# Rows normalised inside the attention stage, and the local layers' set-up moved to the heads of the engines' programs

## The chip, the core and the metric

The kernel runs on one core of one Trainium2 chip. The metric is the device time of one execution in microseconds (us), the median of the runs of a kernel. A profile is one further execution, with a record of every instruction on TensorE (PE), VectorE (DVE), ScalarE (ACT), GpSimd (POOL) and SyncE (SP), and of the transfers that their queues issue. An engine runs its program in order, and waits where the program says that a semaphore must have a value.

## The reference, cut to what matters

Four layers run one after the other on X, 16 sequences of 256 rows of 128 numbers, each on layer-normalised rows and with a residual addition: a state-space scan, a mixture of experts, a full attention of 16 heads, and a block of six layers with windowed attention and a gated feed-forward. This case touches the seam between the last two:

```python
def _layernorm(x, axis=-1, eps=1e-05):
    m = jnp.mean(x, axis=axis, keepdims=True)
    v = jnp.var(x, axis=axis, keepdims=True)
    return (x - m) / jnp.sqrt(v + eps)
# the seam, in words of the layers
x = x + attention(_layernorm(x))       # per sequence: softmax(q k^T + bias) v, projected
y = _layernorm(x)                      # the rows that the six local layers start from
x = x + local_layers(y)                # the un-normalised x is added at the end
```

## The kernel before, in words

X lies in SBUF the whole time, as 32 tiles of 128 rows; a sequence is two tiles. Each layer is a function that opens blocks; a block gives each engine a program of its own, and ends when all engines have ended theirs.

**`full_attention` (L913).** The programs are written out by hand in 18 rounds, b = 0 to 17, of 16 steps h. In round b, TensorE makes the scores of sequence b (`score`), the turned scores of sequence b - 1 (`score_turned`, whose last two heads come in steps 0 and 1 of the next round), and the output of sequence b - 2. VectorE takes the row maxima of each score (`highest`, L1066, one in every step), and in step 10 adds the projected output and the bias to the rows of sequence b - 2 (`add_out`, L1096 and L1099, semaphore `x_ready`). There are two score banks, so `score` of a step waits for the maximum of two steps before. GpSimd cuts q and k of a sequence into three bf16 parts (`parts`); SyncE copies them into the stacks that the scores read (`stack`: 6 small copies, L994 and L995, a wait until they have landed, then 8 larger copies, L1001 and L1003). There are three stacks, so `stack(b)` may begin only when the turned scores of sequence b - 3 are all made:

```python
need(sp, t_made, H * (b - STACKS + 1))
```

The last turned score of sequence b - 3 is made in step 1 of round b - 1. So `stack(b)` runs in round b - 1.

**`normalise_all` (L2288).** Between attention and the local layers it takes mean and variance of all 32 tiles (`layernorm_stats`, L115 to L140, in a block of its own), stores the whole of X to DRAM in one transfer (L2299; the final addition reads it back), waits until that has landed, and normalises the 32 tiles in place (L2308).

**`local_layers` (L1381 on).** A first block sets up constants: SyncE loads bias rows, rotary tables, scales and masks; VectorE cuts the bias rows into three bf16 terms (L1521 to L1526), makes the twelve table products (L1532, L1537), casts the mask and the identity; GpSimd clears 13 buffers (L1549 to L1558). The terms go to DRAM and back into `b1` and `b2`. The block ends when all of that is done. A second block holds the six layers as 96 items (layer by sequence): there SyncE first loads the layer's weights (`load_qkv`, L1602; `load_later`), then the rows of the first item (`attention_rows`, L1627 to L1629), and VectorE's first work is `rotate` (L2074, L2076). In that block a step of TensorE, ScalarE, VectorE and GpSimd stands in a fixed order written by hand.

Of the kernel before, what the change touches and what calls it, by code (L numbers as in the profile page):

```python
# [10 lines left out]
P = 128  # L11
# [901 lines left out]
def full_attention(nc, X, ident, w_q, b_q, w_k, b_k, w_v, b_v, w_o, b_o, table):  # L913
# [10 lines left out]
    with ExitStack() as ctx:  # L924
# [26 lines left out]
        rden, on, oT = sb("rden", [P, TPS, HALF]), sb("on", [P, TPS, H, D]), sb("oT", [P, SEQ])  # L951
        ps_x, ps_q, ps_o, ps_w = ps("ps_x"), ps("ps_q"), ps("ps_o"), ps("ps_w")
# [11 lines left out]
        out_made, out_added, x_ready = sem("out_made"), sem("out_added"), sem("x_ready")  # L964
        LOADS = 16 * 10
# [6 lines left out]
        with nc.Block() as block:  # L972
            @block.sync
            def _(sp):
# [30 lines left out]
                for b in range(SEQS):  # L1005
                    stack(b)
# [3 lines left out]
            def _(pool):  # L1010
# [22 lines left out]
                for b in range(SEQS):  # L1033
                    parts(b)

            @block.vector
            def _(dve):
# [63 lines left out]

                dve.wait_ge(loaded, LOADS)
# [46 lines left out]
                dve.wait_ge(x_ready, SEQS)  # L1149
# [231 lines left out]
def local_layers(nc, X, ident, w_qkv, q_scale, k_scale, w_o, ln_g, ln_b, w_1, b_1, w_2, b_2, rotary, masks):  # L1381
# [12 lines left out]
    with ExitStack() as ctx:  # L1394
# [47 lines left out]
        setup, tables, zeroed = sem("setup"), sem("tables"), sem("zeroed")  # L1442
# [19 lines left out]
        with ExitStack() as inner:  # L1462
            base = oT[:, 0:TPS, :].rearrange("p t (k e) -> p t k e", k=4)
            scale = V[0][:, :, 0:LAYERS * D].rearrange("p x (l e) -> p x l e", l=LAYERS)
            maskf = xn[:, :, :].rearrange("p t (a e) -> p (t a) e", a=2)
            raw = inner.enter_context(nc.sbuf_tensor("l_raw", [P, 39], F32))
            part = inner.enter_context(nc.sbuf_tensor("l_part", [P, 3, 39], BF16))
            terms = nc.dram_tensor("terms", [3, LAYERS * 2 * FF + LAYERS * P], BF16).ap()
            PARTS = 3 + 8 + 2
            ZEROED = 5 + 8  # L1470
            N1, N2 = LAYERS * 2 * FF, LAYERS * P
            ROWS1, COLS1, COLS2 = N1 // 33, 33, N2 // P
            assert ROWS1 * COLS1 == N1 and COLS1 + COLS2 == 39
            with nc.Block() as block:
                @block.sync
                def _(sp):
                    sp.wait_ge(zeroed, 1)
                    sp.dma_start(raw[0:ROWS1, 0:COLS1], b_1.rearrange("l n -> (l n)").rearrange("(p f) -> p f", f=COLS1)
                                 ).then_inc(biases, 16)
                    sp.dma_start(raw[:, COLS1:], b_2.rearrange("l n -> (l n)").rearrange("(p f) -> p f", f=COLS2)  # L1480
                                 ).then_inc(biases, 16)
                    n = 0
                    for dst, src in (
                            (base[:, :, :, :], rotary.rearrange("(t p) k e -> p t k e", p=P)),
                            (scale[:, 0, :, :], q_scale.rearrange("(a l) e -> a l e", a=1).to_broadcast([P, LAYERS, D])),
                            (scale[:, 1, :, :], k_scale.rearrange("(a l) e -> a l e", a=1).to_broadcast([P, LAYERS, D]))):
                        sp.dma_start(dst, src).then_inc(setup, 16)
                        n += 1

                    inside = lambda k: masks[0:WIN, P:P + 2 * WIN].rearrange("p (a e) -> p a e", a=1).to_broadcast([WIN, k, 2 * WIN])  # L1490
                    for r in range(4):
                        rows = slice(WIN * r, WIN * r + WIN)
                        if r < 2:
                            sp.dma_start(maskf[rows, 0, 0:WIN], masks[0:WIN, P - WIN:P]).then_inc(setup, 16)
                            sp.dma_start(maskf[rows, 0, WIN:], masks[0:WIN, 0:WIN]).then_inc(setup, 16)
                            sp.dma_start(maskf[rows, 1:4, :], inside(3)).then_inc(setup, 16)
                            n += 3
                        else:
                            sp.dma_start(maskf[rows, :, :], inside(4)).then_inc(setup, 16)
                            n += 1  # L1500
                    with nc.allow_non_contiguous_dma(reason="small"):
                        sp.dma_start(gain[:, :], ln_g.rearrange("l c -> c l")).then_inc(setup, 16)
                        sp.dma_start(offset[:, :], ln_b.rearrange("l c -> c l")).then_inc(setup, 16)
                    assert n + 2 == PARTS
                    sp.wait_ge(split, 5)
                    for k in range(3):
                        sp.dma_start(terms[k, 0:N1].rearrange("(p f) -> p f", f=COLS1), part[0:ROWS1, k, 0:COLS1]
                                     ).then_inc(parts_out, 16)
                        sp.dma_start(terms[k, N1:].rearrange("(p f) -> p f", f=COLS2), part[:, k, COLS1:]
                                     ).then_inc(parts_out, 16)  # L1510
                    sp.wait_ge(parts_out, 16 * 6)
                    sp.wait_ge(zeroed, ZEROED)
                    sp.dma_start(b1[0:3, :, :].rearrange("p l n -> p (l n)"), terms[:, 0:N1]).then_inc(biases, 16)
                    sp.dma_start(b2[0:3, :, :].rearrange("p l n -> p (l n)"), terms[:, N1:]).then_inc(biases, 16)
                    sp.wait_ge(biases, 16 * 4)
                    sp.wait_ge(setup, 16 * PARTS)

                @block.vector
                def _(dve):
                    dve.wait_ge(biases, 16 * 2)  # L1520
                    nc.vector.tensor_copy(part[:, 0, :], raw[:, :]).then_inc(split, 1)  # L1521
                    for k in range(2):
                        dve.wait_ge(split, 2 * k + 1)
                        nc.vector.tensor_tensor(raw[:, :], raw[:, :], part[:, k, :], ALU.subtract).then_inc(split, 1)
                        dve.wait_ge(split, 2 * k + 2)
                        nc.vector.tensor_copy(part[:, k + 1, :], raw[:, :]).then_inc(split, 1)  # L1526
                    dve.wait_ge(setup, 16 * PARTS)
                    for x in range(2):
                        for t in range(TPS):
                            fac = lambda k: base[:, t, 2 * x + k, :].unsqueeze(1).to_broadcast([P, LAYERS, D])  # L1530
                            by = 8.0 if x == 0 else 1.0
                            nc.vector.scalar_tensor_tensor(out=own[x][:, :, t, :], in0=scale[:, x, :, :], scalar=by, in1=fac(0),  # L1532
                                                           op0=ALU.mult, op1=ALU.mult).then_inc(tables, 1)

                            for hf in range(2):
                                lo, hi = slice(hf * D // 2, (hf + 1) * D // 2), slice((1 - hf) * D // 2, (2 - hf) * D // 2)
                                nc.vector.scalar_tensor_tensor(out=cross[x][:, :, t, lo], in0=scale[:, x, :, hi], scalar=by,  # L1537
                                                               in1=fac(1)[:, :, lo], op0=ALU.mult, op1=ALU.mult
                                                               ).then_inc(tables, 1)
                    nc.vector.tensor_copy(maskb[:, :, :], maskf[:, :, :]).then_inc(tables, 1)  # L1540
                    nc.vector.tensor_copy(identb[:, :], ident[:, :]).then_inc(tables, 1)
                    nc.vector.memset(xf[0:1, 0, D:], 0.0).then_inc(tables, 1)
                    nc.vector.memset(xs[0:1, 0, D:], 0.0).then_inc(tables, 1)
                    dve.wait_ge(tables, 6 * TPS + 4)
                    dve.sem_inc(x_ffn, SEQS)

                @block.gpsimd
                def _(pool):
                    nc.gpsimd.memset(raw[:, :], 0.0).then_inc(zeroed, 1)  # L1549
                    nc.gpsimd.memset(b1[:, :, :], 0.0).then_inc(zeroed, 1)  # L1550
                    nc.gpsimd.memset(b2[:, :, :], 0.0).then_inc(zeroed, 1)
                    nc.gpsimd.memset(ones[:, :], 1.0).then_inc(zeroed, 1)
                    nc.gpsimd.memset(half[:, :], -0.5).then_inc(zeroed, 1)
                    for i in range(2):
                        nc.gpsimd.memset(qz[i][:, :, :, :], 0.0).then_inc(zeroed, 1)
                        nc.gpsimd.memset(PTz[i][:, :, :, :], 0.0).then_inc(zeroed, 1)
# [869 lines left out]
```

## Time and profile before

| what | value |
|---|---|
| runs of the kernel (3) | median 5016.1 us, 5014.97 to 5018.5 us |
| the profiled execution, its own time | 5018.44 us |
| its span (first to last record) | 5016.5 us |
| TensorE, VectorE, ScalarE, GpSimd busy | 4480.6, 3639.1, 3302.5, 3573.0 us |

The span lies inside the execution's own time; 1.9 us are around it. Busy times are shares of stages with different limits, so they are read stage by stage. Attention runs from about 980 to 1381 us of the span, the local layers' items from 1448 to about 5000 us. The granted clock stands beside busy time in the views by stretch: 1.00 is 2.4 GHz and 0.50 is 1.2 GHz.

### The profile page before, as it was taken

How to read it: one execution, taken by the hardware profiler on the slowest of the kernel's cores; microseconds unless marked ns; L12 is line 12 of the kernel's file. 1: busy time of each engine (PE TensorE's matmuls, PEld its weight loads, DVE VectorE, ACT ScalarE, POOL GpSimd, SP SyncE). 2: the span in 40 equal slices, each digit the busy share in tenths (PEclk: the TensorE clock that was granted, in tenths of full speed). 3: DMA queues.
4: the chain of work that ended last, by engine and by line, in shares of the span. 5: the costliest groups of instructions: out<-in, count | busy, mean ns of one | idle time of the engine just before them, and what ended most of it. 6: DMA issues, size and time to landing. Idle time of an engine off the chain costs nothing. (4 is left out here: it accounts for less than half of the span.)

```text
span 5016.5 us, 122905 instructions
## 1 busy us (share of the span) xinstructions
PE 4480.6 (89%) x46344; PEld 3232.7 (64%) x46344; DVE 3639.1 (73%) x6997; ACT 3302.5 (66%) x6248; POOL 3573.0 (71%) x2862
## 2 busy tenths in 40 slices
PE   6677775679938999999999999999999999999996
PEld 4455554467716777677767777677776777677774
DVE  2688884466547777777777777787877777777774
ACT  2666552246616777777777777777777777777774
POOL 0566651121058898889888888889898989889892
PEclk8799997889969999999999999999999999999998
DMA  0000000033211111111111111111111111111111
GB/s 22 10 13 10 13 7 9 12 59 60 41 55 38 38 31 37 44 47 31 39 43 32 46 33 37 44 47 31 38 37 44 39 39 31 43 39 31 38 31 52
DMA packets 184909, 174.62 MB, mean 35 GB/s; under 512 B 127244, under 2 KB 167445, under 8 KB 173464
## 3 DMA queue, kind: packets, MB, share of 16 engines
q1 hardware_dynamic: 181272, 166.56, 14.0%
q8 instruction: 369, 6.05, 0.5%
q14 instruction: 196, 1.61, 0.1%
q10 hardware_dynamic: 3072, 0.40, 0.1%
HBM read 23.91 MB, written 4.22 MB: 6 GB/s over the span
## 5 line engine op out<-in xcount | busy, mean ns | idle before, releaser
L1737 PE MATMUL l_ps_w<-l_Wqkv,l_sT 128*128 128x512 f32 x2304 | 1205.5, 612 | 43.8 <-DVE l_t L2076 40.3
L2227 POOL TENSOR_TENSOR l_qk<-l_qk,l_t 128x512 f32<-128x512 f32 x768 | 972.9, 1272 | 346.7 <-DVE l_t L2076 346.5
L2238 POOL TENSOR_TENSOR l_rn<-l_n,l_half 128x16 f32<-128x16 f32 x384 | 1159.1, 3018 | 32.0
L2247 POOL TENSOR_TENSOR l_qk<-l_qk,l_rn 128x512 f32<-128x512 f32 x768 | 816.1, 1072 | 21.3
L1926 ACT ACTIVATE l_sq<-l_ps_w 128x512 f32<-128x512 f32 x768 | 460.7, 600 | 428.1 <-PE l_ps_w L1737 425.7
L2061 DVE TENSOR_REDUCE l_n<-l_sq 128x8 f32<-128x512 f32 x768 | 503.9, 677 | 22.2 <-ACT l_sq L1926 22.1
L2074 DVE TENSOR_TENSOR l_qk<-l_ps_w,l_ownq 128x512 f32<-128x512 f32 x384 | 263.5, 686 | 344.4 <-ACT l_sq L1926 343.5
L1747 PE MATMUL l_ps_t<-ident,l_qk 128*128 128x128 f32 x3072 | 478.2, 279 | 33.3 <-POOL l_qk L2247 16.2
L1737 PEld LDWEIGHTS l_ps_w<-l_Wqkv,l_sT 128*128 128x128 f32 x2304 | 380.2, 192 | 187.1 <-DVE l_t L2076 68.7
L1747 PEld LDWEIGHTS l_ps_t<-ident,l_qk 128*128 128x128 f32 x3072 | 344.9, 141 | 222.5 <-issue 117.8
L1763 PEld LDWEIGHTS l_ps_s<-l_kT,l_qz 128*64 128x64 f32 x12288 | 425.2, 139 | 29.7 <-issue 1.0
L1763 PE MATMUL l_ps_s<-l_kT,l_qz 128*64 128x64 f32 x12288 | 425.6, 223 | 0.0
L641 POOL TENSOR_TENSOR m_dBu<-m_Bs,m_du 128x512 f32<-128x512 f32 x256 | 324.5, 1276 | 129.9 <-ACT m_Bs L532 124.7
L1791 PEld LDWEIGHTS l_ps_o<-l_PTz,l_Vs 128*64 128x64 f32 x6144 | 310.2, 138 | 132.9 <-issue 131.9
L1791 PE MATMUL l_ps_o<-l_PTz,l_Vs 128*64 128x64 f32 x6144 | 393.5, 227 | 0.8 <-ACT l_oT L1973 0.8
L575 DVE TENSOR_TENSOR_SCAN m_hs<-m_ps_dA,m_dBu 128x512 f32<-128x512 f32 x256 | 312.8, 1222 | 92.4 <-POOL m_dBu L641 48.2
L1791 PE MATMUL l_ps_o<-l_PTz,l_V 128*64 128x64 f32 x6144 | 379.6, 223 | 0.0
L1806 PE MATMUL l_ps_o<-l_Wo,l_oT 128*128 128x128 f32 x3072 | 358.8, 275 | 0.0
L1806 PEld LDWEIGHTS l_ps_o<-l_Wo,l_oT 128*128 128x128 f32 x3072 | 350.6, 192 | 0.0
L2131 DVE BATCH_NORM_STATS2 l_stats<-l_xf 128x6 f32<-128x128 f32 x192 | 46.7, 285 | 372.9 <-DMA l_xf<-X 372.9
L1791 PEld LDWEIGHTS l_ps_o<-l_PTz,l_V 128*64 128x64 f32 x6144 | 311.5, 139 | 0.0
L1946 ACT COPY l_qz<-l_ps_t 64x512 f32<-64x512 f32 x384 | 221.2, 576 | 102.2 <-PE l_ps_t L1747 98.5
(289 smaller groups left out, 10182.3 us busy)
## 6 DMA issues: line engine op xcount, KB each, us to landing
l_Vs<-l_V SPq DMA_DIRECT2D x96, 768.0 KB, 5.3
l_Vs<-l_V SPq DMA_DIRECT2D x96, 128.0 KB, 5.3
l_Wqkv<-in_w_qkv_dram SPq DMA_DIRECT2D x12, 768.0 KB, 4.7
m_stack<-m_T SPq DMA_DIRECT2D x192, 32.0 KB, 1.9
a_qs<-a_qs SPq DMA_DIRECT2D x96, 64.0 KB
a_ks<-a_ks SPq DMA_DIRECT2D x32, 192.0 KB
l_xs<-X SPq DMA_DIRECT2D x96, 64.0 KB
l_xf<-X SPq DMA_DIRECT2D x96, 64.0 KB
```

What stands on the lines that cost most here:

```text
L575: nc.vector.tensor_tensor_scan(hs[k % 2][:, :, :].rearrange("p j l -> p (j l)"), ps_dA[k % 2][:, :], dBu[k % RING][:, :, :].rearrange("p j ...
L641: nc.gpsimd.tensor_tensor(dBu[k % RING][:, :, :], Bs[k % RING][:, :, :], du[g][:, :].unsqueeze(1).to_broadcast([P, NS, SEQ]), ALU.mult).th ...
L1737: nc.tensor.matmul(ps_w[j % 2][:, :], sT[:, t * P:t * P + P], Wqkv[:, c * CH:c * CH + CH], start=True, stop=True).then_inc(qkv_made, 1)
L1747: ins = nc.tensor.transpose(ps_t[:, x * P:x * P + P], qk[:, 4 * t + c, x * P:x * P + P], ident[:, :])
L1763: ins = nc.tensor.matmul(ps_s[g % 2][r:r + D, c0:c0 + 2 * WIN], qz[s][:, 2 * g + x, w, :], kT[s][:, 2 * g + x, w * WIN:w * WIN + 2 * WIN], ...
L1791: ins = nc.tensor.matmul(ps_o[D * hf:D * hf + D, c0:c0 + P].rearrange("p (e o q) -> p e o q", e=2, o=2)[:, :, odd, :], (V if odd else Vs)[ ...
L1806: ins = nc.tensor.matmul(ps_o[:, t * P:t * P + P], oT[:, j, t * P:t * P + P], Wo[:, half_l, j, :].rearrange("p a n -> p (a n)"), start=(j ...
L1926: nc.scalar.activation(sq[c % 2][:, :], ps_w[j % 2][:, :], ACT.Square).then_inc(sq_done, 1)
L2061: nc.vector.tensor_reduce(n2[:, t, HC * c:HC * c + HC], sq[c % 2][:, :].rearrange("p (h e) -> p h e", h=HC), AX_X, ALU.add).then_inc(n2_ma ...
L2227: nc.gpsimd.tensor_tensor(qk[:, 4 * t + c, :], qk[:, 4 * t + c, :], t2[c % 2][:, :], ALU.add).then_inc(roped, 1)
L2238: nc.gpsimd.tensor_tensor(rn[:, t, heads], n2[:, t, heads], half[:, :], ALU.pow).then_inc(powed, 1)
L2247: nc.gpsimd.tensor_tensor(v, v, rn[:, t, HC * c:HC * c + HC].unsqueeze(2).to_broadcast([P, HC, D]), ALU.mult).then_inc(scaled, 1)
```

## The change

Three functions change. `normalise_all` goes; `full_attention` takes over its work, sequence by sequence; the set-up block of `local_layers` goes, and its instructions stand at the heads of the second block's programs, with waits at the first use of what they make.

In attention, VectorE gets three pieces in the round that adds sequence b - 2: `moments` in step 11, `spread` in step 12, `norm_rows` in step 15. GpSimd gets the power (`inverse`), SyncE the store of one sequence's two tiles (`keep`).

```diff
+                def keep(b):
+                    sp.wait_ge(x_ready, b + 1)
+                    need(sp, stored, 16 * b)
+                    at = slice(b * TPS, b * TPS + TPS)
+                    sp.dma_start(store[:, at, :], X[:, at, :]).then_inc(stored, 16)
-                for b in range(SEQS):
-                    stack(b)
+                for b in range(SEQS + 4):
+                    if b < SEQS:
+                        stack(b)
+                    if b >= 4:
+                        keep(b - 4)
...
+                def inverse(b):
+                    pool.wait_ge(var_ready, b + 1)
+                    need(pool, x_normed, b)
+                    nc.gpsimd.tensor_tensor(scale[:, :], var[:, :], root[:, :], ALU.pow).then_inc(scale_ready, 1)
-                for b in range(SEQS):
-                    parts(b)
+                for b in range(SEQS + 4):
+                    if b < SEQS:
+                        parts(b)
+                    if b >= 4:
+                        inverse(b - 4)
...
+                def moments(b):
+                    dve.wait_ge(x_ready, b + 1)
+                    for t in range(TPS):
+                        nc.vector.bn_stats(stats[:, t, :], X[:, b * TPS + t, :]).then_inc(bn_done, 1)
+                def spread(b):
+                    dve.wait_ge(bn_done, TPS * (b + 1))
+                    for t in range(TPS):
+                        nc.vector.bn_aggr(mv[:, t, :], stats[:, t, :]).then_inc(aggr_done, 1)
+                    dve.wait_ge(aggr_done, TPS * (b + 1))
+                    nc.vector.tensor_scalar(var[:, :], mv[:, :, 1], EPS, None, ALU.add).then_inc(var_ready, 1)
+                def norm_rows(b):
+                    dve.wait_ge(scale_ready, b + 1)
+                    dve.wait_ge(stored, 16 * (b + 1))
+                    for t in range(TPS):
+                        at = b * TPS + t
+                        ins = nc.vector.tensor_scalar(X[:, at, :], X[:, at, :], mv[:, t, 0:1], scale[:, t:t + 1],
+                                                      ALU.subtract, ALU.mult)
+                    ins.then_inc(x_normed, 1)
...
+                            if h == 11:
+                                moments(b - 2)
+                            if h == 12:
+                                spread(b - 2)
+                            if h == 15:
+                                norm_rows(b - 2)
-                dve.wait_ge(x_ready, SEQS)
+                dve.wait_ge(x_normed, SEQS)
```

In the local layers SyncE's program now begins so (`constants` are the rotary, scale and mask transfers, `bias_rows` the bias rows, gain and offset, `bias_terms` the way of the terms to DRAM and back):

```diff
+                attention_rows(0, 0)
                 load_qkv(0, 0)
+                constants()
                 load_qkv(0, 1)
+                bias_rows()
                 load_later(0)
+                bias_terms()
```

VectorE's head clears the two edge rows and frees `attention_rows`, then casts the identity, makes the table products, casts the mask and cuts the bias rows, and then enters its items. GpSimd's head clears the same 13 buffers in another order, the large bias buffer last. TensorE waits for tables and clears ahead of its first windowed scores, ScalarE ahead of its first value copy.

On SyncE, in attention, where the stack of a round ends and that of the next begins (`a_qs` and `a_ks` are the stacks, `a_QK` the parts), there stood before:

```order
L1001 DMA a_qs<-a_qs 8x4096 x4
L1003 DMA a_ks<-a_ks 24x4096
L1001 DMA a_qs<-a_qs 8x4096 x2
L1003 DMA a_ks<-a_ks 24x4096
L994 DMA a_qs<-a_QK 8x16x256
```

and now, from the fifth stack on:

```order
L1005 DMA a_qs<-a_qs 8x4096 x4
L1007 DMA a_ks<-a_ks 24x4096
L1005 DMA a_qs<-a_qs 8x4096 x2
L1007 DMA a_ks<-a_ks 24x4096
L1013 DMA store<-X 128x256
L998 DMA a_qs<-a_QK 8x16x256
```

One store stands behind each of the last 12 of the 16 stacks; the first, behind stack 4, is that of sequence 0. Four more follow the last stack's own without a stack between them.

On VectorE, from step 10 of a round to step 2 of the next (`a_nmax` the maxima, `a_ps_s` the score banks, `X` the rows), there stood before:

```order
L1096 TENSOR_TENSOR X<-X,a_ps_w 128x256
L1099 TENSOR_TENSOR X<-X,a_bo 128x256
L1066 TENSOR_REDUCE a_nmax<-a_ps_s 128x2 x2
L1074 TENSOR_TENSOR a_mf<-a_ps_x,a_mb 16x128
L1066 TENSOR_REDUCE a_nmax<-a_ps_s 128x2
L1079 TENSOR_TENSOR a_mb<-a_mf,a_mb 16x128
L1066 TENSOR_REDUCE a_nmax<-a_ps_s 128x2
L1087 RECIPROCAL a_rden<-a_ps_w 128x16
L1089 TENSOR_TENSOR a_on<-a_ps_w,a_rden 128x2x64
L1066 TENSOR_REDUCE a_nmax<-a_ps_s 128x2 x4
```

and now, from `moments` on:

```order
L1128 BN_STATS a_rowstats<-X 128x6 x2
L1089 TENSOR_REDUCE a_nmax<-a_ps_s 128x2
L1097 TENSOR_TENSOR a_mf<-a_ps_x,a_mb 16x128
L1133 BN_AGGR a_mv<-a_rowstats 128x2 x2
L1135 TENSOR_SCALAR a_rowvar<-a_mv 128x2
L1089 TENSOR_REDUCE a_nmax<-a_ps_s 128x2
L1102 TENSOR_TENSOR a_mb<-a_mf,a_mb 16x128
L1089 TENSOR_REDUCE a_nmax<-a_ps_s 128x2
L1110 RECIPROCAL a_rden<-a_ps_w 128x16
L1112 TENSOR_TENSOR a_on<-a_ps_w,a_rden 128x2x64
L1089 TENSOR_REDUCE a_nmax<-a_ps_s 128x2
L1142 TENSOR_SCALAR X<-X,a_mv,a_scale 128x128 x2
```

Seven instructions come in a round. The last two, which normalise a sequence's rows, stand ahead of the maxima of the next round's first scores, in the round in which the rows got their last addition.

On VectorE at the local layers' begin (`l_raw` and `l_part` the bias rows and their terms, `l_xn` holds the mask) the casts stood first, in the set-up block:

```order
L1521 CAST l_part<-l_raw 128x39
L1524 TENSOR_TENSOR l_raw<-l_raw,l_part 128x39
L1526 CAST l_part<-l_raw 128x39
L1532 SCALAR_TENSOR_TENSOR l_ownq<-l_V,l_oT 128x6x64
L1537 SCALAR_TENSOR_TENSOR l_crossq<-l_V,l_oT 128x6x32 x2
```

and now they stand last in VectorE's head:

```order
L2248 SCALAR_TENSOR_TENSOR l_crossk<-l_V,l_oT 128x6x32 x2
L2252 CAST l_maskb<-l_xn 128x256
L2254 CAST l_part<-l_raw 128x39
L2257 TENSOR_TENSOR l_raw<-l_raw,l_part 128x39
L2259 CAST l_part<-l_raw 128x39
```

The five instructions on the bias rows moved behind the table products and the mask; the items follow them.

## Rows read from the trace of the kernel before

**Rows 1.** Busy time in a round of attention and in the stretch after it
```profile
core 0: us, PE busy (x) PEld busy (x) DVE busy (x) ACT busy (x) POOL busy (x), PEclk, DMA share, GB/s
1101.00:1122.00 21.00, 20.58 (x255) 16.46 (x253) 14.12 (x32) 12.88 (x29) 3.60 (x5) 1.00 0.37 58
...
1381.00:1448.00 67.00, 0.00 (x0) 0.00 (x0) 28.81 (x92) 0.00 (x0) 21.30 (x15) 0.50 0.28 86
```

**Rows 2.** The order of time on VectorE around round 3's end (start, us, instruction, idle)
```profile
1102.49 0.43 DVE L1099 TENSOR_TENSOR X<-X,a_bo 128x256 f32<-128x256 f32 x1
...
1107.33 0.68 DVE L1066 TENSOR_REDUCE a_nmax<-a_ps_s 128x2 f32<-128x512 f32 x1
...
1108.90 1.48 DVE L1066 TENSOR_REDUCE a_nmax<-a_ps_s 128x2 f32<-128x512 f32 x2 [0.90 <-PE a_ps_s L1279]
```

**Rows 3.** The order of time on TensorE, third score of the next round
```profile
1109.99 0.27 PE L1279 MATMUL a_ps_s<-a_ks,a_qs 72*128 72x256 bf16 x1
```

**Rows 4.** The order of time on SyncE's queue, end of one stack, then the next
```profile
1102.33 0.74 SPq L1003 DMA_DIRECT2D a_ks<-a_ks  x1
...
1110.08 0.65 SPq L994 DMA_DIRECT2D a_qs<-a_QK  x1
...
1123.44 0.73 SPq L1003 DMA_DIRECT2D a_ks<-a_ks  x1
```

**Rows 5.** The order of time on GpSimd, the last of a sequence's parts
```profile
1101.15 1.16 POOL L1031 TENSOR_TENSOR a_QK<-a_QKf,a_QK 128x512 bf16<-128x512 f32 x1
```

**Rows 6.** Transfers by line: size of one, us from issue to landing
```profile
a_qs<-a_mb ACTq DMA_DIRECT2D x96, 4.0 KB, 2.3
...
l_Wqkv<-in_w_qkv_dram SPq DMA_DIRECT2D x12, 768.0 KB, 4.7
```

**Rows 7.** Busy time and DMA share behind the last copy of a stack
```profile
1124.00:1126.00 2.00, 2.00 (x31) 1.49 (x24) 1.29 (x4) 1.08 (x3) 0.00 (x0) 1.00 0.79 98
...
1126.00:1128.00 2.00, 2.00 (x27) 1.89 (x25) 1.66 (x5) 0.92 (x3) 0.00 (x0) 1.00 0.41 82
```

**Rows 8.** The order of time on TensorE, where attention's first scores begin
```profile
1025.47 0.37 PE L1279 MATMUL a_ps_s<-a_ks,a_qs 72*128 72x256 bf16 x1 [17.55 <-DMA a_ks<-a_ks]
```

**Rows 9.** Busy time at either granted clock, first rounds of attention
```profile
1026.00:1035.00 9.00, 8.82 (x46) 6.08 (x45) 6.06 (x11) 0.37 (x1) 0.00 (x0) 0.50 0.41 59
...
1042.00:1052.00 10.00, 8.73 (x58) 6.83 (x57) 5.04 (x10) 3.77 (x7) 0.00 (x0) 0.50 0.42 71
...
1047.00:1051.00 4.00, 4.00 (x29) 3.34 (x27) 1.97 (x5) 1.86 (x5) 0.00 (x0) 0.50 0.53 84
...
1057.00:1061.00 4.00, 4.00 (x59) 3.16 (x53) 2.84 (x6) 2.78 (x7) 3.39 (x4) 1.00 0.02 4
```

**Rows 10.** Instructions of single lines, local layers: ns min/median/max
```profile
L2131 DVE BATCH_NORM_STATS2 l_stats<-l_xf x192: 274/286/296, 1552.2 to 4981.2; 128x6 f32<-128x128 f32 x192
...
L2145 DVE TENSOR_SCALAR l_xn<-l_xf,l_mv,l_rstd x192: 333/341/1283, 1558.6 to 4983.1; 128x128 f32<-128x128 f32 x192
...
L2255 POOL TENSOR_TENSOR l_rstd<-l_var,l_half x96: 693/697/1143, 1557.5 to 4982.1; 128x2 f32<-128x2 f32 x96
```

**Rows 11.** The order of time on VectorE, from attention's end to the local layers
```profile
1380.32 0.42 DVE L1099 TENSOR_TENSOR X<-X,a_bo 128x256 f32<-128x256 f32 x1
1382.23 1.92 DVE L115 BATCH_NORM_STATS2 stats_n<-X  x8 [1.49 <-PEq L42]
...
1419.79 3.41 DVE L1526 CAST l_part<-l_raw 128x39 bf16<-128x39 f32 x1
...
1452.03 0.69 DVE L2074 TENSOR_TENSOR l_qk<-l_ps_w,l_ownq 128x512 f32<-128x512 f32 x1 [21.97 <-ACT l_sq L1926]
```

**Rows 12.** The order of time on GpSimd, set-up of the local layers (13 clears)
```profile
1415.19 0.13 POOL L1549 MEMSET l_raw<- 128x39 f32 x1 [17.86 <-POOLq L2296]
...
1419.65 3.51 POOL L1555 MEMSET l_qz<- 128x4096 f32 x1
...
1429.92 1.01 POOL L1558 MEMSET l_Vs<- 32x1024 f32 x1
```

More of the change, by code:

```diff
@@ L1460, in local_layers @@
         SHIFTV = 16 * 2
[L1462 to L1556, printed above, removed]
-                        nc.gpsimd.memset(kT[i][:, :, 0:WIN], 0.0).then_inc(zeroed, 1)
-                        nc.gpsimd.memset(Vs[i][0:WIN, 0, :], 0.0).then_inc(zeroed, 1)
-                    pool.wait_ge(zeroed, ZEROED)
@@ L1561, in local_layers @@
+        assert ROWS1 * COLS1 == N1 and COLS1 + COLS2 == 39
         T_BANK = ((6, 1), ("x", 0), (7, 1), (0, 0), (1, 0), (2, 0), (3, 0), (4, 0), (5, 0))
@@ new lines, in bias_rows @@
+                def bias_rows():
+                    sp.wait_ge(zeroed, 1)
+                    sp.dma_start(raw[0:ROWS1, 0:COLS1], b_1.rearrange("l n -> (l n)").rearrange("(p f) -> p f", f=COLS1)
+                                 ).then_inc(biases, 16)
+                    sp.dma_start(raw[:, COLS1:], b_2.rearrange("l n -> (l n)").rearrange("(p f) -> p f", f=COLS2)
+                                 ).then_inc(biases, 16)
+                    with nc.allow_non_contiguous_dma(reason="small"):
+                        sp.dma_start(gain[:, :], ln_g.rearrange("l c -> c l")).then_inc(gains_in, 16)
+                        sp.dma_start(offset[:, :], ln_b.rearrange("l c -> c l")).then_inc(gains_in, 16)
@@ new lines, in bias_terms @@
+                def bias_terms():
+                    sp.wait_ge(split, 5)
+                    for k in range(3):
+                        sp.dma_start(terms[k, 0:N1].rearrange("(p f) -> p f", f=COLS1), part[0:ROWS1, k, 0:COLS1]
+                                     ).then_inc(parts_out, 16)
+                        sp.dma_start(terms[k, N1:].rearrange("(p f) -> p f", f=COLS2), part[:, k, COLS1:]
+                                     ).then_inc(parts_out, 16)
+                    sp.wait_ge(parts_out, 16 * 6)
+                    sp.wait_ge(zeroed, ZEROED)
+                    sp.dma_start(b1[0:3, :, :].rearrange("p l n -> p (l n)"), terms[:, 0:N1]).then_inc(biases, 16)
+                    sp.dma_start(b2[0:3, :, :].rearrange("p l n -> p (l n)"), terms[:, N1:]).then_inc(biases, 16)
@@ L1657, in turn @@
                     next_qkv(l, k - 1, 0)
-                    attention_rows(i, (k) % SEQS)
+                    if not isinstance(i, int) or i > 0:
+                        attention_rows(i, (k) % SEQS)
                     ff_rows(i - 3, (k - 3) % SEQS)
@@ L1752, in scores @@
                             return
+                        if isinstance(n, int) and n == 0 and g == 0:
+                            pe.wait_ge(tables, TABLES)
+                            pe.wait_ge(zeroed, ZEROED)
                         if g % 2 == 0:
@@ L1822, in hidden @@
                             return
+                        if isinstance(n, int) and n == 0 and t == 0 and k == 0:
+                            pe.wait_ge(zeroed, ZEROED)
+                            pe.wait_ge(biases, 16 * 4)
                         if t == 0 and k == 0:
@@ L1978, in ff_input @@
                             return
+                        if isinstance(n, int) and n == 0:
+                            act.wait_ge(gains_in, 16 * 2)
                         act.wait_ge(ft_made, n + 1)
@@ L2282, in turn @@
                     a.scale(0, 0)
+                nc.gpsimd.memset(raw[:, :], 0.0).then_inc(zeroed, 1)
+                nc.gpsimd.memset(half[:, :], -0.5).then_inc(zeroed, 1)
+                for i in range(2):
+                    nc.gpsimd.memset(kT[i][:, :, 0:WIN], 0.0).then_inc(zeroed, 1)
+                    nc.gpsimd.memset(PTz[i][:, :, :, :], 0.0).then_inc(zeroed, 1)
+                    nc.gpsimd.memset(Vs[i][0:WIN, 0, :], 0.0).then_inc(zeroed, 1)
+                    nc.gpsimd.memset(qz[i][:, :, :, :], 0.0).then_inc(zeroed, 1)
+                nc.gpsimd.memset(ones[:, :], 1.0).then_inc(zeroed, 1)
+                nc.gpsimd.memset(b2[:, :, :], 0.0).then_inc(zeroed, 1)
+                nc.gpsimd.memset(b1[:, :, :], 0.0).then_inc(zeroed, 1)
+                pool.wait_ge(zeroed, ZEROED)
                 items(pool, steps, turn)
         sem.clear()
-def normalise_all(nc, X, store):
-    with ExitStack() as ctx:
-        mean = ctx.enter_context(nc.sbuf_tensor("n_mean", [P, TILES], F32))
-        rstd = ctx.enter_context(nc.sbuf_tensor("n_rstd", [P, TILES], F32))
-        stored = ctx.enter_context(nc.semaphore("n_stored"))
-        normed = ctx.enter_context(nc.semaphore("n_normed"))
-        layernorm_stats(nc, X, mean, rstd, "n")
-        with nc.Block() as block:
-            @block.sync
-            def _(sp):
-                sp.dma_start(store, X[:, :, :]).then_inc(stored, 16)
-            @block.vector
-            def _(dve):
-                dve.wait_ge(stored, 16)
-                with dve.Fori(0, TILES // 8) as r:
-                    for k in range(8):
-                        t = bass.ds(8 * r + k, 1)
-                        row = X[:, t, :].rearrange("p a c -> p (a c)")
-                        nc.vector.tensor_scalar(row, row, mean[:, t], rstd[:, t],
-                                                ALU.subtract, ALU.mult).then_inc(normed, 1)
-                dve.wait_ge(normed, TILES)
 def add_and_store(nc, X, store, out):
```

69 lines of the change are left out of this document (65 added, 4 removed).

## The prediction

> **What bounds the kernel now.** I read the view by stretches first. In a round of attention TensorE is busy 20.58 of 21 us at the granted clock of 1.00, VectorE only 14.12 [rows 1]: attention runs at TensorE's pace, and a little more work on VectorE has room. In the 67 us behind attention no matmul runs at all [rows 1]. The order of time on VectorE then gives the ends of that seam: the last addition ends at 1380.32 + 0.42 = 1380.74, the first work of the local layers begins at 1452.03 [rows 11], so 71.3 us lie between. Two questions follow: what is left of the 71.3 us, and what the pieces moved into attention cost there.
>
> For the second I read, in round 3, VectorE, SyncE and GpSimd side by side. Sequence 1 gets its last addition at 1102.49 + 0.43 = 1102.92, and the maximum of step 15 ends at 1107.33 + 0.68 = 1108.01 [rows 2]. GpSimd has the parts of sequence 5 ready at 1102.31 [rows 5]. Yet SyncE, idle since 1103.07, begins to copy them only at 1110.08, and ends the stack at 1123.44 + 0.73 = 1124.17 [rows 4]. The 7 us of idleness are the wait for a free stack: its condition is met by step 1 of the next round. The reader is to see that the stack copied after the end of round 3 is that of sequence 5.
>
> **Attention: a wait across SyncE's queue.** `norm_rows` of sequence 1 stands in round 3, step 15, and waits until its rows are stored. The store of sequence 1 stands behind the stack of sequence 5 in SyncE's program. That stack begins only in the next round, 1110.08 - 1108.01 = 2.07 us after VectorE has come to `norm_rows` [rows 2, 4], and takes 1124.17 - 1110.08 = 14.09 us. No circle closes: the two scores and turned scores of steps 0 and 1 that free the stack need only maxima taken before `norm_rows`. But behind it on VectorE are queued the maxima of the next round; two score banks let TensorE go on for steps 0 and 1, and the score of step 2 then waits. TensorE and ScalarE stop with VectorE. The path of each such round:
>
> - From `norm_rows` to the begin of the stack 2.07 us, the stack 14.09.
> - From the last copy's issue to the store's landing: no row of before shows a transfer of 128 KB from SBUF behind a stack. The smallest transfer of attention, 4 KB, needs 2.3 us to land [rows 6]; that is the lower end. The transfer engines are still busy with the copies for 3.9 us behind the last issue (share 0.79, then 0.41 up to 1128.0) [rows 7]; if the store comes wholly behind that, 3.9 + 2.3 = 6.2 us. I take 4.2, nearer to the end of the copies, because most of the store's own landing can run beside them.
> - The Trainium skill (DMA: Bandwidth & Descriptors, section Queues, rings and completion order) says that a completion count lands only after every earlier write of the same transfer engine. By that the store cannot land before the copies have drained, and the 2.3 us are out; with 2.3 the sum would be 12 x 1.9 = 23 us lower. The shares of rows 7 show the engines busy that long, not whose semaphore waits.
> - `norm_rows` itself, two of 0.341 us [rows 10], with the wait 0.7. Then the first maximum, 0.7, and TensorE's step 2 begins: 0.8.
> - Off this comes what lay there before: step 2's score began at 1109.99, so 1.98 us behind 1108.01 [rows 2, 3].
> - TensorE's clock. It has then been idle some 20 us. Where attention begins it had been idle for 17.55 us [rows 8], and worked for the 9 us of 1026 to 1035 at 0.50, the lower level (1.2 GHz), and again for the 10 us of 1042 to 1052 [rows 9]. In four full us it makes 29 matmul records at 0.50 and 59 at 1.00 [rows 9], and a round is at TensorE's pace, so 10 us at the lower level lose 10 x (1 - 29/59) = 5.1. I take 5.0; the 9 us give 4.6.
> - The Trainium skill (TensorE: Matmul & The Clock Gate, section HAM oscillation — how this bites in real kernels) has a loop in which each pass waits for a transfer and therefore starts slow each time. It would put the 5.0 into every one of the rounds; if attention's steady rounds kept their level the sum would be 60 us lower. The two restarts of rows 9 agree with the page; no steady round of before has such a wait.
>
> Sum of one: 2.07 + 14.09 + 4.2 + 0.7 + 0.8 - 1.98 + 5.0 = 24.9 us. It comes 12 times: the stores of sequences 0 to 11 stand behind stacks 4 to 15. The last four have no stack ahead of them, and are issued when the rows are added; there step 15 lies 1108.01 - 1102.92 = 5.1 us behind, enough for the 2.3 us of a landing. 12 x 24.9 = 299 us.
>
> The other five new instructions of a round (two `moments` at 0.286 us [rows 10], two `spread`, one addition) lie beside TensorE's work; VectorE has 7 us free in a round. GpSimd's power (0.697) is done before step 15. Cost nothing, at most 0.8 us where the maximum of the next step comes late.
>
> **The seam.** Behind the last addition now come the store of one sequence (3.3 us, between the 2.3 of 4 KB and the 4.7 of a 768 KB load [rows 6]) with statistics and power beside it, `norm_rows` 0.7, and the end of the block, 1.5 us as before [rows 11]: 5.5 us. The whole-X statistics, store and normalising go.
>
> Then VectorE's head decides when `rotate` begins. GpSimd's 13 clears take from 1415.19 to 1429.92 + 1.01, 15.7 us [rows 12]; now the long one comes last. A cast of VectorE waits for a clear under way: the cast of 1419.79 lasted 3.41 us and ended at 1423.20, where the clear of 1419.65 had ended at 1423.16 [rows 11, 12]. So mask and bias casts end behind the clears: 15.9, and five small pieces on the bias rows, some 2 us, give 18. The bounds: if these casts find a gap, 13; if the bias rows land late, behind two halves of the weights that need 4.7 us each [rows 6] and eleven issues, 23. The first rows and then the first half of the weights are two landings of 2.3 to 4.7 us one behind the other, with four issues: about 11 us, so the first product and its squares wait for VectorE, not it for them. `attention_rows` of the second item now stands behind `bias_terms`, which ends with eight issues and two landings behind VectorE's head, some 8 us; TensorE turns those rows only behind all twelve projections of the first item, each of which waits for a `rotate`. Nothing is late there.
>
> So `rotate` begins 5.5 + 18 = 23.5 us behind the last addition, not 71.3: 47.8 saved, with bounds of 43 and 53. Its place in the items is as before, so the gain stays.
>
> **The sum.** The profiled execution took 5018.4 us. 5018.4 + 299 - 48 = 5269. The median of the runs lies 2.3 us under it: 5267 us. Own range: with 2.3 us of landing and 4.6 of clock, 22.6 a round, 271, and a gain of 53: 5234. With 6.2, 5.1 and 0.8 for the other pieces, 27.8, 334, and a gain of 43: 5307.
>
> **Rivals.**
> - TensorE keeps or quickly regains the upper level. For it: it is wholly busy on both sides of the wait. Against: rows 8 and 9. Then 19.9 a round, 239, and 5018.4 + 239 - 48 - 2.3 = 5207.
> - It stays at the lower level for the whole round. A round takes 21.1 us, from last copy to last copy [rows 4], so from step 2 to the last maximum it is 21.1 - 1.98 = 19.1; at 29 records for 59 that would be 38.9: 19.8 lost instead of 5.0, 39.7 a round, 476, and 5018.4 + 476 - 48 - 2.3 = 5444. Against it: after 10 us the clock had risen both times.
> - The other side: the store gets out early. Should SyncE issue it in the idle 7 us between 1103.07 and 1110.08, it lands by 1106 to 1107.5, ahead of 1108.01, and no round waits; 5016.1 - 48 = 4968. It decides itself at step 15: landing before it costs nothing, after it everything. For it, only that the queue is idle there; against it, the order of the two rows on SyncE: the next thing in the queue is the stack.
> - The seam gives nothing, since the head of VectorE waits for weights and biases as long as the block did: 5315.
>
> **Chances.** The forecast 0.76; clock kept 0.11; clock lost for the round 0.05; store early 0.05; seam without gain 0.03. What a measurement of this kernel tells from no change is about 0.2%, 10 us. All but the early store are slower by far more: faster 0.05, the same 0.01, slower 0.94. The range reaches from the first rival to beyond the last: 5200 to 5325; the forecast's own is 5234 to 5307.
>
> **What would show it.** On VectorE, 12 waits of about 20 us ahead of L1142, ended by a transfer `store<-X`, none in the last four rounds; L1013 on SyncE behind the eighth copy of each stack; rounds of about 46 us; a granted clock of 0.50 behind each wait, and 1.00 later; about 24 us from the last L1122 to the first `rotate`, with casts at its end held by the last clear. I am wrong if the waits ahead of L1142 are short, or if the store is issued before the stack. The size is wrong if the store's landing or the stretch at 0.50 is.

## The result, and the profile after

The changed kernel takes 5247.0 us (median, 5240.4 to 5247.6) and the kernel before 5015.9 us in the runs beside it: a ratio of 1.0457, 95% interval 1.0439 to 1.0475. It is 4.6% slower, near the forecast of 5267 us and inside its range. The profiled execution took 5246.84 us, its span is 5245.1 us.

Of VectorE's `norm_rows`, by its line: shortest, median and longest duration in ns, then what VectorE waited for ahead of it (us in sum, times).

```profile
L1142 DVE TENSOR_SCALAR X<-X,a_mv,a_scale x32: 339/343/347, 1105.9 to 1658.5; 128x128 f32<-128x128 f32 x32
its engine sat idle before it (us, times) until:
  DMA store<-X: 260.2, 12
  POOL a_scale L1049: 0.9, 1
```

Twelve waits for a store, 260.2 / 12 = 21.68 us each; the other four sequences wait for none (the last of all waits 0.9 us for GpSimd's power). One round on VectorE, from the additions of sequence 0 to those of sequence 1 (start, us, instruction, idle before it and what ended it):

```profile
1078.79 0.42 DVE L1122 TENSOR_TENSOR X<-X,a_bo 128x256 f32<-128x256 f32 x1
...
1083.63 0.68 DVE L1089 TENSOR_REDUCE a_nmax<-a_ps_s 128x2 f32<-128x512 f32 x1
1105.86 0.60 DVE L1142 TENSOR_SCALAR X<-X,a_mv,a_scale 128x128 f32<-128x128 f32 x2 [21.55 <-DMA store<-X]
...
1122.44 0.43 DVE L1122 TENSOR_TENSOR X<-X,a_bo 128x256 f32<-128x256 f32 x1
...
1127.29 0.68 DVE L1089 TENSOR_REDUCE a_nmax<-a_ps_s 128x2 f32<-128x512 f32 x1
```

The maximum of step 15 (1083.63) ends, 21.55 us of idleness follow, then the two normalisations and the next round. In [rows 2] the maximum that stands behind step 15 comes after 0.90 us of idleness. SyncE's queue in the next round, from the first copy of its stack to the store:

```profile
1130.15 0.67 SPq L998 DMA_DIRECT2D a_qs<-a_QK  x1
...
1143.57 0.73 SPq L1007 DMA_DIRECT2D a_ks<-a_ks  x1
1144.41 1.02 SPq L1013 DMA_DIRECT2D store<-X  x1
```

and VectorE where that store has landed:

```profile
1149.65 0.60 DVE L1142 TENSOR_SCALAR X<-X,a_mv,a_scale 128x128 f32<-128x128 f32 x2 [21.68 <-DMA store<-X]
```

Step 15 ended at 1127.97, the stack began 2.18 us later, was issued in 14.15 us, its store stood at 1144.41 and VectorE went on 5.24 us behind that, at 1149.65: the chain that the prediction spelled out. The clock, in stretches across the first wait (length, busy us and instructions of each engine, granted clock, DMA share, GB/s):

```profile
core 0: us, PE busy (x) PEld busy (x) DVE busy (x) ACT busy (x) POOL busy (x), PEclk, DMA share, GB/s
1086.00:1090.00 4.00, 0.57 (x7) 0.26 (x5) 0.00 (x0) 1.04 (x3) 0.00 (x0) 1.00 0.25 50
1090.00:1092.00 2.00, 0.00 (x0) 0.00 (x0) 0.00 (x0) 0.00 (x0) 0.00 (x0) 0.69 0.62 78
1092.00:1106.00 14.00, 0.00 (x0) 0.00 (x0) 0.14 (x1) 0.00 (x0) 0.00 (x0) 0.50 0.43 69
1106.00:1110.00 4.00, 2.88 (x20) 2.34 (x20) 3.29 (x8) 0.60 (x1) 0.00 (x0) 0.50 0.02 4
1110.00:1112.00 2.00, 2.00 (x23) 0.89 (x22) 0.45 (x2) 0.93 (x3) 0.00 (x0) 0.69 0.00 0
1112.00:1127.00 15.00, 14.58 (x175) 12.17 (x172) 10.43 (x27) 8.59 (x19) 4.24 (x5) 1.00 0.01 2
```

TensorE's restart in the next round:

```profile
1107.12 0.39 PE L1329 MATMUL a_ps_s<-a_ks,a_qs 72*128 72x256 bf16 x1 [20.55 <-DVE a_nmax L1089]
```

The clock is at 1.00 at the begin of the wait, falls between 1090 and 1092, is at 0.50 for the rest of it and through TensorE's first 4 us of work, from 1107.12 into the stretch that ends at 1112, and at 1.00 from there on. All twelve waits show this; TensorE's work at 0.50 behind them lasts 4.1 to 5.5 us. The seam, on VectorE:

```profile
1655.92 0.42 DVE L1122 TENSOR_TENSOR X<-X,a_bo 128x256 f32<-128x256 f32 x1
...
1658.22 0.60 DVE L1142 TENSOR_SCALAR X<-X,a_mv,a_scale 128x128 f32<-128x128 f32 x2 [0.86 <-POOL a_scale L1049]
1660.39 0.11 DVE L2234 MEMSET l_xs<- 1x64 f32 x1 [1.57 <-PEq L42]
...
1671.92 0.56 DVE L2244 SCALAR_TENSOR_TENSOR l_ownq<-l_V,l_oT 128x384 f32<-128x384 f32 x1 [10.20 <-DMA l_V<-in_k_scale_dram]
...
1675.95 0.29 DVE L2252 CAST l_maskb<-l_xn 128x256 bf16<-128x256 f32 x1
1676.41 0.19 DVE L2254 CAST l_part<-l_raw 128x39 bf16<-128x39 f32 x1 [0.17 <-DMA l_raw<-in_l_b_dram]
...
1677.42 0.68 DVE L2092 TENSOR_TENSOR l_qk<-l_ps_w,l_ownq 128x512 f32<-128x512 f32 x1
```

Last addition to first `rotate`: 1677.42 - 1656.34 = 21.1 us where [rows 11] have 71.3. The long wait in it, 10.20 us, is for the key scales to land; from there VectorE works almost without a pause. The last clear of GpSimd ends at 1675.83, shortly before the mask's cast begins, which is therefore not held and takes 0.29 us:

```profile
1672.33 3.50 POOL L2338 MEMSET l_b<- 128x4092 bf16 x1
```

**The books.** The last additions of sequences 0 and 12 lie twelve periods apart:

```profile
1081.54 0.42 DVE L1099 TENSOR_TENSOR X<-X,a_bo 128x256 f32<-128x256 f32 x1
```

```profile
1331.88 0.42 DVE L1099 TENSOR_TENSOR X<-X,a_bo 128x256 f32<-128x256 f32 x1
```

```profile
1608.54 0.43 DVE L1122 TENSOR_TENSOR X<-X,a_bo 128x256 f32<-128x256 f32 x1
```

Before, (1331.88 - 1081.54) / 12 = 20.86 us a round; after, (1608.54 - 1078.79) / 12 = 44.15. So 23.3 us a round, 279.4 in all, are lost, and 50.2 gained at the seam. What is left of the 228.6 us between the spans is -2.8 ahead of the first of these additions, -1.1 in attention's last rounds, and +3.2 in the items of the local layers, 0.6 us less together, and not explained one by one.

### The profile page after: what moved, and what is told of

The parts are those of the page before. It is cut to its first block and busy times, and to the rows that moved or that the text cites. A ratio compares the mean times of both kernels' runs of the same rounds, so it can differ in the third digit from the quotient of the medians.

```text
span 5245.1 us, 122831 instructions
## 1 busy us (share of the span) xinstructions
PE 4507.7 (86%) x46344; PEld 3239.7 (62%) x46344; DVE 3636.6 (69%) x7038; ACT 3301.5 (63%) x6248; POOL 3580.6 (68%) x2877
## 5 line engine op out<-in xcount | busy, mean ns | idle before, releaser
L1237 ACT ACTIVATE a_PT<-a_ps_t 128x512 f32<-128x512 f32 x256 | 148.8, 597 | 375.7 <-PE a_ps_t L1347 371.8
L1329 PE MATMUL a_ps_s<-a_ks,a_qs 72*128 72x256 bf16 x512 | 151.6, 298 | 267.5 <-DVE a_nmax L1089 248.8
L1038 POOL CAST a_QK<-a_QKf 128x512 bf16<-128x512 f32 x16 | 10.8, 673 | 463.2 <-ACT a_QKf L1214 463.2
```

## The experiments

The theory: the whole loss is VectorE waiting, with TensorE and ScalarE behind it, for a store that stands behind another sequence's copies in SyncE's program; the seam's gain is untouched by it. Rivals: the added work or the traffic costs the time; the queue is slow whoever waits; the two halves of the seam are not independent. Each kernel was timed beside the kernel before, which took 5016.3 us beside lag3, lag3_late, heads_only and fill, and 5015.0 beside the others. A diff is against the changed kernel unless the text says otherwise.

**lag3: the store one stack earlier.**

```diff
-                for b in range(SEQS + 4):
+                for b in range(SEQS + 3):
                     if b < SEQS:
                         stack(b)
-                    if b >= 4:
-                        keep(b - 4)
+                    if b >= 3:
+                        keep(b - 3)
```

> One line moved: the store of sequence b - 3, not b - 4, stands behind stack(b), so that it is issued in the round that adds the sequence, about 1103.1 us in the example round. Theory (the cost is the wait across SyncE's queue): the 12 waits of 21.68 us ahead of L1142 shrink to 0 to 0.6 us each (a landing of 5.1 us behind 1103.1 is 1108.2, against 1108.0 where VectorE comes to it), TensorE never idles in a steady round, and the time is 4966 to 4980 us. Rival (the added instructions, or the traffic of the stores, cost the time in attention wherever the store stands): the rounds stay over 40 us and the time stays near 5230.

Measured: 4971.5 us, 0.9915 of before (0.9902 to 0.9929). The waits by line, and a round's stretch:

```profile
  DMA store<-X: 7.7, 11
```

```profile
1098.00:1119.00 21.00, 20.58 (x253) 16.29 (x251) 15.26 (x39) 12.67 (x29) 4.20 (x6) 1.00 0.40 62
```

7.7 us in 11 waits: ten of 0.3 to 0.7 us, about as expected, and one of 3.0, ahead of the rows of sequence 12, whose store stands behind the last stack. TensorE is busy 20.58 of 21.00 us at 1.00, as in [rows 1], with VectorE's 15.26 us for 14.12. One number in SyncE's program makes the difference of 276 us; the added instructions and the stores cost at most some 0.1 us a round (20.96 us for 20.86).

**lag3_late: no wait at all.** As lag3, and `norm_rows` in the next round.

```diff
-                            if h == 15:
-                                norm_rows(b - 2)
+                        if live(b - 3) and h == 7:
+                            norm_rows(b - 3)
+                norm_rows(SEQS - 1)
                 dve.wait_ge(x_normed, SEQS)
```

> As lag3, and the rows of a sequence are normalised in step 7 of the following round, the last after the loop. Theory: no wait ahead of L1142 at all in any round, 4966 us, at most 7 us under lag3 (12 times 0.6). Rival (what is left in lag3 beside the wait is VectorE's extra work): both take the same time, above 4975.

Measured: 4974.6 us, 0.9909 (0.9896 to 0.9923). No wait for a store is left, and the time is that of lag3 within the intervals; the gain of up to 7 us over lag3 that was expected did not come. In either kernel twelve rounds from the last additions of sequence 0 on take 20.96 us each, so lag3's short waits ahead of `norm_rows` cost nothing that shows.

**late10: the store as late as in the changed kernel, the waiting later.** `norm_rows(b - 3)` stands in step 10 of the next round.

```diff
-                            if h == 15:
-                                norm_rows(b - 2)
+                        if live(b - 3) and h == 10:
+                            norm_rows(b - 3)
+                norm_rows(SEQS - 1)
```

> The store stays where the changed kernel has it, behind stack(b + 4); only the waiting moves: the rows of sequence b - 3 are normalised in step 10 of the next round, the last sequence after the loop. Theory (the round pays what is left of the store's way when VectorE comes to it): landing at 21.68 us behind the place of the old wait, VectorE comes some 15.8 us behind it, so a wait of 5 to 6 us, of which TensorE has some 2 covered by its two banks: 4 to 6 us a round, with up to 1.5 of clock, so 4968 + 47 to 90 = 5015 to 5058 us. Rival (the rounds are long because the store and the copies stand in one queue, whoever waits): above 5200.

Measured: 5055.9 us, 1.0084 (1.0068 to 1.0099), at the upper end. The waits by line, then VectorE and TensorE behind the first of them, and the clock there:

```profile
  DMA store<-X: 67.7, 12
```

```profile
1102.47 0.60 DVE L1142 TENSOR_SCALAR X<-X,a_mv,a_scale 128x128 f32<-128x128 f32 x2 [5.47 <-DMA store<-X]
```

```profile
1103.73 0.40 PE L1330 MATMUL a_ps_s<-a_ks,a_qs 72*128 72x256 bf16 x1 [5.07 <-DVE a_nmax L1089]
```

```profile
1102.00:1104.00 2.00, 0.27 (x2) 0.21 (x3) 1.53 (x6) 0.00 (x0) 0.00 (x0) 0.50 0.01 4
1104.00:1106.00 2.00, 2.00 (x14) 1.87 (x13) 1.95 (x8) 0.85 (x2) 0.70 (x1) 0.50 0.00 0
1106.00:1108.00 2.00, 2.00 (x16) 1.63 (x14) 0.92 (x3) 0.14 (x2) 0.00 (x0) 0.50 0.02 4
1108.00:1110.00 2.00, 2.00 (x27) 1.17 (x26) 0.92 (x2) 1.14 (x3) 0.00 (x0) 0.91 0.01 2
```

The wait is what is left of the store's way, 67.7 / 12 = 5.64 us, as expected. That TensorE has 2 us of it covered was wrong: in the round shown it idles for 5.07 of 5.47 us, and its first 4 to 5 us of work are at 0.50, which by 29 records for 59 [rows 9] is another 2.3, an estimate. Against lag3_late a round costs (5055.9 - 4974.6) / 12 = 6.8 us, more than the wait itself. So it is the place of the waiter against the place of the store that counts, not the queue alone.

**ahead: the store between the small and the large copies.**

```diff
                     need(sp, stack_in, COPIES * b)
+                    if b >= 4:
+                        keep(b - 4)
                     for i in range(TERMS):
...
                     if b < SEQS:
                         stack(b)
-                    if b >= 4:
+                    else:
                         keep(b - 4)
```

> The changed kernel, with the store of sequence b - 4 issued inside stack(b), behind the wait for its six small copies and ahead of its eight large ones, some 7.9 us behind the stack's begin and not 14.15. Theory (the 5.35 us of landing in the changed kernel are the copies ahead of the store on the transfer engines, a store that finds them free lands in about 1.7 us as the last four do): a wait of 2.1 + 7.9 + 1.7 to 2.3 = 11.7 to 12.3 us, 9.4 to 10 less than 21.68, 12 times, so 5127 to 5135 us. Rival (a store of 128 KB lands in some 5.1 us wherever it stands, and the last four are the exception): a wait of 15.1 us, 5168 us.

Measured: 5127.7 us, 1.0227 (1.0211 to 1.0243), at the lower end of the theory's range. `norm_rows` by its line (it is L1144 here), and the store's landing from issue (shortest, median, longest), of the changed kernel and of this one:

```profile
  DMA store<-X: 143.1, 12
```

```profile
DMA to landing us min/median/max: 1.7/5.1/5.2
```

```profile
DMA to landing us min/median/max: 1.7/1.7/1.9
```

The wait is 143.1 / 12 = 11.93 us. The same 128 KB land in 1.7 us ahead of the eight large copies and in 5.1 behind them: 3.4 us of the landing are the copies ahead of it. The Trainium skill (DMA: Bandwidth & Descriptors, section Queues, rings and completion order) lets a completion count land only behind the earlier writes of its transfer engine; these two medians agree, though the runs show the store's time and not each engine's count.

**fill and fill91: TensorE kept at work in the wait.** 84 or 91 matmuls into a bank that nobody reads then.

```diff
+                def fill(b):
+                    pe.wait_ge(exp_done, H * (b - 1))
+                    for k in range(84):
+                        nc.tensor.matmul(ps_t[0][:, :], identb[:, :], nearb[:, 0, 0:4, :].rearrange("p h k -> p (h k)"),
+                                         start=True, stop=True, skip_group_check=True)
...
+                        if h == 2 and 3 <= b <= 14:
+                            fill(b)
                         if live(b):
                             score(b, h)
```

> The changed kernel with 84 more matmuls of TensorE ahead of the scores of step 2 in each of the 12 rounds that wait, into a bank that nobody reads then; they keep TensorE at work for some 18 us of the 21.7 us wait and change no result. Theory (part of a round's cost is the clock at 0.50 for about 4.5 us behind the wait): the granted clock stays 1.00 across the wait, the 22.1 us from norm_rows to the last maximum fall to about 20.5, and the time falls by 12 times 1.6, 19 us, to 5228. By the prediction's 5.0 a round it would fall by 60, to 5187. Rival (the low clock behind the wait costs nothing, as VectorE or the banks hold these steps): 5247, no change; more than 5247 if the fillers themselves delay step 2.

> As fill with 91 matmuls in place of 84, some 1.5 us more, so that the gap between the last filler and the score of step 2 falls from 1.97 us to about 0.5. In fill the granted clock was 1.00 in the wait but 0.50 to 0.65 for some 3 us behind that gap. Theory (the rest of the clock's cost hangs on that gap): no low stretch behind the wait, and up to 0.7 us a round less than fill, 5216 us. Rival (the clock falls behind the wait however short the gap): 5224, as fill.

Measured: 5224.1 us, 1.0416 (1.0402 to 1.0430), with 84, and 5217.2 us, 1.0406 (1.0392 to 1.0420), with 91. With 84 the gap behind the fillers was 1.97 us in the round shown, and the clock, at 1.00 in the wait, went down behind it:

```profile
1103.62 0.28 PE L1329 MATMUL a_ps_s<-a_ks,a_qs 72*128 72x256 bf16 x1 [1.97 <-DVE a_nmax L1089]
```

```profile
1103.00:1104.00 1.00, 0.38 (x5) 0.38 (x6) 1.00 (x2) 0.00 (x0) 0.00 (x0) 1.00 0.00 0
1104.00:1105.00 1.00, 1.00 (x12) 0.84 (x10) 0.94 (x3) 0.26 (x1) 0.00 (x0) 0.65 0.00 0
1105.00:1106.00 1.00, 1.00 (x9) 0.69 (x6) 0.93 (x3) 0.34 (x1) 0.00 (x0) 0.50 0.00 0
1106.00:1107.00 1.00, 1.00 (x12) 0.41 (x15) 0.37 (x2) 0.76 (x2) 0.00 (x0) 0.50 0.00 0
1107.00:1108.00 1.00, 1.00 (x13) 0.30 (x6) 0.00 (x0) 0.01 (x1) 0.00 (x0) 0.64 0.00 0
1108.00:1109.00 1.00, 1.00 (x13) 0.95 (x12) 0.51 (x1) 0.49 (x2) 0.00 (x0) 1.00 0.00 0
```

So it went in six of the twelve rounds, with gaps of 1.7 to 2.1 us; in the other six, with gaps of 1.2 to 2.4, the clock stayed at 1.00, so the length of this gap alone does not decide it. With 91 the gap was 0.34 us in the round shown, and the granted clock was 1.00 throughout the wait and the round behind it. It was 1.00 behind all twelve waits; the one low stretch in these rounds lies inside the tenth wait (0.92 over 1460 to 1482). The fillers do not hold up what follows: in eleven of the twelve rounds step 2 begins 1.26 us behind the end of VectorE's wait, as in the changed kernel (1107.12 - 1105.86). The wait and the round behind it with 91, then the last additions of sequences 0 and 12:

```profile
1080.00:1102.00 22.00, 21.14 (x120) 10.10 (x114) 0.26 (x2) 2.58 (x6) 0.00 (x0) 1.00 0.38 61
1102.00:1123.00 21.00, 19.74 (x234) 15.12 (x233) 15.04 (x38) 10.39 (x23) 4.24 (x5) 1.00 0.01 3
```

```profile
1074.63 0.43 DVE L1122 TENSOR_TENSOR X<-X,a_bo 128x256 f32<-128x256 f32 x1
```

```profile
1579.37 0.42 DVE L1122 TENSOR_TENSOR X<-X,a_bo 128x256 f32<-128x256 f32 x1
```

A round takes (1579.37 - 1074.63) / 12 = 42.06 us with 91, 44.15 without: the clock costs 2.1 us a round, 25 in all. Of the 30 us between the times some 4 lie ahead of the first of these additions, where no filler stands (1078.79 against 1074.63). That the two kernels with fillers differ in what the clock did is read from the traces; their times, 5224 and 5217, lie no further apart than their intervals.

**heads_only and rows_only: the two halves of the seam.** The first keeps attention and `normalise_all` of before and takes the new `local_layers`; the second takes attention as in lag3_late and keeps the old set-up block.

```diff
+                attention_rows(0, 0)
                 load_qkv(0, 0)
+                constants()
                 load_qkv(0, 1)
+                bias_rows()
                 load_later(0)
+                bias_terms()
```

This is SyncE's part of it in heads_only, against the kernel before; rows_only has lag3_late without these lines and those that go with them.

> Attention and the normalising of all rows stay as in the kernel before; only the set-up of the local layers goes into the heads of the programs. Before, the set-up block and the first item's begin lay between 1414.7 and 1452.03, 37.3 us; in the changed kernel the first rotate lies some 17.6 us behind the block's begin. Theory (the two parts of the change are independent): 20 us saved, 4996 us. Rival (the head saves only because the rows are ready early, and here TensorE or VectorE wait for the same transfers as the block did): within 5 us of before, 5011 to 5021.

> The other half of the change alone: rows normalised inside attention, without the stalls (as in lag3_late), and the set-up of the local layers in a block of its own as in the kernel before. Theory (the seam's gain is two independent parts): heads_only saved 17 of about 43, so 26 are left for this one, 4990 us. Rival (the set-up block's waits were hidden in part behind the whole-row pass, so the two gains overlap): 5005 or more; or they only come together: 5000 or more.

Measured: heads_only 4999.2 us, 0.9964 (0.9951 to 0.9978), and rows_only 4990.2 us, 0.9949 (0.9935 to 0.9962). 17.2 and 24.8 us, together 42.0; both in one, lag3 and lag3_late gave 44.9 and 41.8. The halves add up, as far as the intervals of some 7 us to either side can tell. The head is the same work in the one as in the other: heads_only's last normalisation ends at 1416.78, its first `rotate` follows 17.5 us later,

```profile
1414.64 2.14 DVE L2314 TENSOR_SCALAR X<-X,n_mean,n_rstd  x8 [0.29 <-issue]
...
1428.94 0.56 DVE L2194 SCALAR_TENSOR_TENSOR l_ownq<-l_V,l_oT 128x384 f32<-128x384 f32 x1 [10.27 <-DMA l_V<-in_k_scale_dram]
...
1434.26 0.68 DVE L2042 TENSOR_TENSOR l_qk<-l_ps_w,l_ownq 128x512 f32<-128x512 f32 x1
```

with the same wait for the scales, 10.27 us.

lag3 and lag3_late beat both kernels, by 45 and 42 us against the one before.

## Why the prediction came out as it did

The direction, the mechanism of the loss and the count were right: twelve waits ahead of L1142, ended by a store, none for a store in the last four rounds, and the store behind the eighth copy. lag3 shows that the loss hangs on that one order. By its terms:

- **Begin and length of the stack:** 2.07 + 14.09 predicted, 2.18 + 14.15 measured.
- **Landing:** 4.2 predicted, between bounds of 2.3 and 6.2; 21.68 - 16.33 = 5.35 measured. The choice was too low: the term was to be read as all of the drained copies, 3.9 us [rows 7], plus a landing, and ahead shows the landing itself as 1.7; 5.6, near the 5.35, would have been their sum. The thought that most of the store's landing runs beside the copies is what failed. 12 x 1.15 = 14 us too little.
- **`norm_rows` and the way to step 2:** 0.7 + 0.8 predicted, 1107.12 - 1105.86 = 1.26 measured.
- **Clock:** 5.0 predicted, 2.1 measured (fill91). This is the step that was off most: it took the 10 us at 0.50 of [rows 9] for the time that a restart needs, and each restart here needs about half of that. Of 4.1 to 5.5 us at work, 1 - 29/59 is 2.1 to 2.8 us, an estimate; fill91 gives the lower end. 12 x 2.9 = 35 us too much. Only the first of the two stretches in [rows 9] follows a long wait (the 17.55 us of [rows 8]). The second, whose 10 us the term took, does not: between the two the clock was up and TensorE busy for 4.98 of 7.00 us, with no idle time over 0.91 us, so its 10 us are not the length of a restart behind a long wait. The first alone gives the prediction's 4.6, still more than twice what was measured:

```profile
1035.00:1042.00 7.00, 4.98 (x47) 3.16 (x46) 5.75 (x12) 1.39 (x4) 3.52 (x4) 0.99 0.60 97
```

- **The other pieces of a round:** at nothing, up to 0.8; lag3's rounds are 20.96 us for 20.86.
- **Seam:** 47.8 predicted, 50.2 measured. The five pieces on the bias rows took 1677.42 - 1676.41 = 1.0 us, not 2; the store of the last sequence had landed in 1.7 us, not 3.3. The clears were named as what ends the head, and this reason failed: no cast waited for a clear (0.29 us for the mask's, where [rows 11] have 3.41 for a cast beside a clear). What ends the head is the landing of the key scales, behind a wait of 10.2 us, with the tables and casts in a row behind it, and at 1676.41 the landing of the bias rows, by 0.17 us. The prediction had the second as a bound and not the first. That 18 us came near the 17.0 from 1660.39 to 1677.42 is luck: the last clear ends at 1675.83, and the table products, from 1671.92 on, end at about the same time. This is read from the traces; no run tests it.

To the 24.9 us a round come 0.2 and 1.15, and 0.2 and 2.9 go: 23.1, where 23.3 were measured. So two terms were mis-sized, to opposite sides: the clock alone would have put the time 35 us under the forecast, the landing took 14 of that back, and 20 are left. That they partly cancel is luck. The rival with the clock kept has its condition refuted: without fillers the clock went down in all twelve waits. fill91, where the clock is kept, took 5217 us; the rival's 5207 is near it without the clock's 5.0, but with the landing that was 14 us too low. The Trainium skill (TensorE: Matmul & The Clock Gate, section HAM oscillation — how this bites in real kernels) tells of a loop whose every pass restarts slow. Here all twelve restarts are slow, and the share of the clock in the loss is 25 of 279 us, the standstill nearly all the rest.

## What to carry to other kernels

When a wait is added to an engine, look up what stands ahead of the releasing instruction in its own queue, and in which round that runs: here one stack too far back in the order cost 23 us a round, and one number took it back. Before a stall is priced, take its three parts from rows apart: the way to the issue, the landing behind what is queued on the transfer engines, and the restart at a lower clock; the last is the one for which one stretch from the begin of a stage is a poor measure.

## What was not expected of the hardware

- The same 128 KB store lands in 1.7 us ahead of the eight large copies, in 5.1 behind them.
- At the first scores of attention, behind 17.55 us of waiting, the clock stayed at 0.50 for more than the 9 us of work in [rows 9]; behind the 22 us waits it did for 4.1 to 5.5 us, behind late10's of 5.5 us for 3.2 to 6.5. What makes the first one longer was not tried.
- In fill the granted clock was still 1.00 when TensorE went back to work at 1103.62, and fell to 0.50 with TensorE busy. This came in six of fill's twelve rounds and behind none of fill91's waits; what decides it stays open.
